# One-core graph attention with layer norm: biases by another queue, a size test on TensorE, and prologue work moved between engines

### Which function is being tuned?

```python
# x: 4096 x 128 float32, adj: 4096 x 4096 int32 (about 0.8% ones, diagonal set)
in_fts = W @ x.T
f1 = (w1 @ in_fts).T + b1
f2 = (w2 @ in_fts).T + b2
logits = f1 + f2.T
bias_mat = where(adj > 0, 0.0, -1e9)
coefs = softmax(leaky_relu(logits) + bias_mat, axis=-1)
out = layernorm(x + coefs @ x, axis=-1)
```

### What does the change do?

Five things are done. Both biases are added to f1 and none to f2: b1 and b2 are loaded by GpSimd's queue instead of ScalarE's into a column of two, and one TensorE product spreads their sum later in its order. VectorE no longer adds biases to f2, and leaves the sums of four columns of f2 to ScalarE, which also copies TensorE's part of f2 out of PSUM. ScalarE no longer squares x: TensorE multiplies the high part of the first table with itself (32 products of 128 x 128 by 128), VectorE takes the maximum, and the limits of the test are changed to fit. ScalarE scales the last chunk of the first table in VectorE's place. GpSimd computes the low parts of the two denominator columns in VectorE's place.

```diff
...
-        brow = sb("brow", [1, 2], F32)
-        vsb = sb("vsb", [P, D + 4], F32)
-        b12 = vsb[:, D + 2:D + 4]
+        brow = sb("brow", [2, 1], F32)
+        b12 = sb("b12", [P, 1], F32)
+        vsb = sb("vsb", [P, D + 2], F32)
...
             pool.wait_ge(ident_zero, 1)
             pool.affine_select(out=ident[:, :], in_=ident[:, :], compare_op=ALU.not_equal, fill=1.0,
                                base=0, pattern=[[-1, P]], channel_multiplier=1).then_inc(consts_ready, 1)
+            pool.dma_start(brow[0:1, :], b1.partition_broadcast(1)).then_inc(brow_in, 16)
+            pool.dma_start(brow[1:2, :], b2.partition_broadcast(1)).then_inc(brow_in, 16)
             pool.memset(same[:, :], 1.0).then_inc(same_step, 1)
             pool.memset(mhalf[:, :], -0.5)
             pool.memset(xeps[:, D:DV], LOW * TINY)
...
             pool.wait_ge(same_step, 2)
             pool.affine_select(out=same[:, :], in_=same[:, :], compare_op=ALU.is_ge, fill=0.0, base=SQ - 1,
                                pattern=[[SQ, A], [0, SQ]], channel_multiplier=-1).then_inc(consts_ready, 1)
+
+
+            for i, m in enumerate((1, 0)):
+                pool.wait_ge(den_hi[m], 1)
+                pool.tensor_scalar(dlow[:, m], btv[m][:, :, D], -LOW, None, ALU.mult).then_inc(den_step, 1)
+                pool.wait_ge(den_step, i + 1)
+                pool.wait_ge(cs_ready[m], 1)
+                pool.tensor_tensor(btv[m][:, :, DV + D], dlow[:, m], cs[:, m, :], ALU.add).then_inc(den_ready[m], 1)
 
 
             pool.wait_ge(f1_made, 2)
...
             pool.wait_ge(rng_step, 2)
             pool.tensor_tensor(rng[:, 1:2], rng[:, 1:2], gst[:, 2:3], ALU.add).then_inc(rng_step, 1)
             pool.tensor_scalar(rng[:, 0:1], rng[:, 0:1], F2_SPAN, None, ALU.is_le).then_inc(rng_step, 1)
-            pool.tensor_scalar(rng[:, 2:3], gst[:, 3:4], X_MAX ** 2, None, ALU.is_le).then_inc(rng_step, 1)
-            pool.tensor_scalar(rng[:, 3:4], gst[:, 3:4], X_MIN ** 2 * NK * D, None, ALU.is_ge).then_inc(rng_step, 1)
+            pool.tensor_scalar(rng[:, 2:3], gst[:, 3:4], (SCALE * X_MAX) ** 2, None, ALU.is_le).then_inc(rng_step, 1)
+            pool.tensor_scalar(rng[:, 3:4], gst[:, 3:4], (SCALE * X_MIN) ** 2 * N, None, ALU.is_ge).then_inc(rng_step, 1)
             pool.wait_ge(rng_step, 6)
             pool.tensor_scalar(rng[:, 1:2], rng[:, 1:2], F_ABS, None, ALU.is_le).then_inc(rng_step, 1)
             pool.tensor_tensor(rng[:, 2:3], rng[:, 2:3], rng[:, 3:4], ALU.mult).then_inc(rng_step, 1)
...
         def _(act):
             act.dma_start(wrow[0:1, :], w1).then_inc(w12_in, 16)
             act.dma_start(wrow[1:2, :], w2).then_inc(w12_in, 16)
-            act.dma_start(brow[:, 0:1], b1.partition_broadcast(1)).then_inc(brow_in, 16)
-            act.dma_start(brow[:, 1:2], b2.partition_broadcast(1)).then_inc(brow_in, 16)
             for h in range(BCH):
                 for a in range(A // 2, A):
                     load_x(act, a, h)
...
                 act.activation(xT[:, b * 512:(b + 1) * 512], ps[:, 4 + b % 2, :], ACT.Copy,
                                accum_out=xt8[:, b:b + 1]).then_inc(xT_ready, 1)
 
-            def square(h):
-                act.wait_ge(xl_in[h], 16 * A)
-
-                if h:
-                    act.wait_ge(squares_ready, h)
-                act.activation(junk[:, :], xl[:, h * CN * D:(h + 1) * CN * D], ACT.Square,
-                               accum_out=squares[:, h:h + 1]).then_inc(squares_ready, 1)
+            def f2_copy(i):
+
+                b = F2_PE[i]
+                bank, at = (0, F2_AT[0] + b * KB) if b < FIRST else (7, F2_AT[1] + (b - FIRST) * KB)
+                act.wait_ge(f1_made if b < FIRST else f2_made, 1)
+                act.activation(f2l[:, b * KB:(b + 1) * KB], ps[:, bank, at:at + KB], ACT.Copy).then_inc(f2l_act, 1)
+
+            def f2_sums(n0, n1):
+                act.wait_ge(xv_ready, 3)
+                for n in range(n0, n1):
+                    ins = act.activation(junk[:, (n - n0) * D:(n - n0 + 1) * D], xv[:, n * D:(n + 1) * D], ACT.Copy,
+                                         accum_out=f2l[:, n:n + 1])
+                ins.then_inc(f2l_act, 1)
+
+            def scale_first(n0, n1):
+
+                act.wait_ge(cs_ready[1], 1)
+                for n in range(n0, n1):
+                    h, i = n // CN, n % CN
+                    ins = act.activation(ybuf[:, h, i], xl_chunk(h)[:, i], ACT.Copy, scale=cs[:, 1, n:n + 1])
+                ins.then_inc(y1_act, 1)
 
             def scales(m, src):
 
...
                     act.wait_ge(y_act, h + 1)
                 elif m == 0:
                     act.wait_ge(y_ready[0], h - 1)
+                elif h == BCH - 1:
+                    act.wait_ge(y1_act, 2)
                 else:
                     act.wait_ge(y_ready[1], h + 1)
                 act.activation(btv[m][:, h * CN:(h + 1) * CN, 0:D], ybuf[:, h], ACT.Copy,
...
             xT_out(0)
             load_far(0, 0)
             xT_out(1)
-            square(0)
             load_far(1, 1)
             xT_out(2)
-            square(1)
+            f2_copy(0)
+            f2_sums(2 * CN, 2 * CN + KB)
+            f2_copy(1)
             load_far(2, 2)
-            xT_out(3)
+            act.wait_ge(b12_made, 1)
+            act.activation(b12[:, :], ps[:, 6, D + 2:D + 3], ACT.Copy).then_inc(b12_ready, 1)
             act.wait_ge(f2l_ready, 4)
+            act.wait_ge(f2l_act, 3)
             act.activation(de[:, :], f2l[:, :], ACT.Exp, scale=NEG_SLOPE).then_inc(exp_ready, 1)
             scales(1, de)
-            square(2)
+            xT_out(3)
+            scale_first(3 * CN, 3 * CN + KB)
             xT_out(4)
             act.wait_ge(f2b_ready, 1)
             act.wait_ge(nf1l_ready, 1)
...
             act.wait_ge(cast_done, 1)
             load_far(QT, 0)
             xT_out(7)
-            square(3)
+            scale_first(3 * CN + KB, NK)
             split_x(1, 2)
             signs(1, 1, between=lambda: split_x(1, 3))
             rows_out()
...
 
         @block.vector
         def _(dve):
-            def f2_products(i, n0, n1):
+            def f2_products(i, n0, n1, s0=None):
 
                 w = n1 - n0
+                s0 = n0 if s0 is None else s0
                 dve.wait_ge(xl_in[n0 // CN], 16 * A)
                 dve.tensor_tensor(xv.rearrange("p (n d) -> p n d", n=NK)[:, n0:n1, :],
                                   xl.rearrange("p (n d) -> p n d", n=NK)[:, n0:n1, :],
                                   vsb[:, None, 0:D].to_broadcast([P, w, D]), ALU.mult).then_inc(xv_ready, 1)
                 dve.wait_ge(xv_ready, i + 1)
-                dve.tensor_reduce(f2raw[:, n0:n1], xv.rearrange("p (n d) -> p n d", n=NK)[:, n0:n1, :], AX_X,
-                                  ALU.add).then_inc(f2raw_ready, 1)
-
-            def f2_biased(src, n0, n1):
-                dve.tensor_scalar(f2l[:, n0:n1], src, b12[:, 1:2], None, ALU.add).then_inc(f2l_ready, 1)
+                dve.tensor_reduce(f2l[:, s0:n1], xv.rearrange("p (n d) -> p n d", n=NK)[:, s0:n1, :], AX_X,
+                                  ALU.add).then_inc(f2l_ready, 1)
 
             def f2_rows():
 
...
                 dve.scalar_tensor_tensor(out=btv[m][:, part, DV:DV + D], in0=btv[m][:, part, 0:D], scalar=-LOW,
                                          in1=ybuf[:, h], op0=ALU.mult, op1=ALU.add).then_inc(table_ready[m], 1)
 
-            def low_den(m):
-                dve.wait_ge(den_hi[m], 1)
-                dve.scalar_tensor_tensor(out=btv[m][:, :, DV + D], in0=btv[m][:, :, D], scalar=-LOW, in1=cs[:, m, :],
-                                         op0=ALU.mult, op1=ALU.add).then_inc(den_ready[m], 1)
-
             def cast(t, c, q):
                 dve.wait_ge(nat_in[c], 16 * A * (q + 1))
                 dve.tensor_scalar(mn[:, c % 2], nat[:, c], 0, EDGE, ALU.is_gt, ALU.mult).then_inc(cast_done, 1)
...
             dve.wait_ge(w12_made, 1)
             dve.tensor_copy(w12[:, :], ps[:, 7, 256:258]).then_inc(w12_ready, 1)
             dve.wait_ge(v_made, 1)
-            dve.tensor_copy(vsb[:, :], ps[:, 6, 0:D + 4]).then_inc(vsb_ready, 1)
+            dve.tensor_copy(vsb[:, :], ps[:, 6, 0:D + 2]).then_inc(vsb_ready, 1)
             dve.wait_ge(vsb_ready, 1)
 
             f2_products(0, KB, 2 * KB)
             f2_products(1, 3 * KB, 4 * KB)
-            f2_products(2, 2 * CN, 3 * CN)
-            dve.wait_ge(f1_made, 1)
-            f2_biased(ps[:, 0, F2_AT[0]:F2_AT[0] + KB], 0, KB)
-            dve.wait_ge(f2raw_ready, 1)
-            f2_biased(f2raw[:, KB:2 * KB], KB, 2 * KB)
-            dve.wait_ge(consts_ready, 2)
-            spread_f1(0, 0, FIRST * KB, 0, 0)
+            f2_products(2, 2 * CN, 3 * CN, 2 * CN + KB)
             f2_products(3, 3 * CN, 4 * CN)
-            dve.wait_ge(f2_made, 1)
-            f2_biased(ps[:, 7, F2_AT[1]:F2_AT[1] + KB], 2 * KB, 3 * KB)
-            dve.wait_ge(f2raw_ready, 4)
-            f2_biased(f2raw[:, 3 * KB:], 3 * KB, NK)
```

(44 more changed lines are left out.)

### What does the profiler show before the change?

How to read it: one execution, slowest core, us unless ns; L and a number is a source line. 1 busy time by engine, 2 the same in 40 slices (tenths; PEclk the granted TensorE clock), 3 DMA queues, 4 the chain that set the end, 5 groups by cost and what they waited for, 6 DMA issues and landing times.

```text
span 273.8 us, 5925 instructions
## 1 busy us (share of the span) xinstructions
PE 257.2 (94%) x2163; PEld 223.8 (82%) x2163; DVE 244.6 (89%) x316; ACT 195.9 (72%) x285; POOL 64.0 (23%) x92
## 2 busy tenths in 40 slices
PE   2999969799999999999999999999999999999991
PEld 2989747688888888888888888888888888888880
DVE  1898999996998899999999999999999999999943
ACT  2669999939999999997499729982998196012140
POOL 2000045940000015201620063006300630063330
PEclk9999999999999999999999999999999999999999
DMA  6999999999999999999999999999999999501020
GB/s 188 275 294 314 321 323 284 263 260 314 329 326 327 328 327 326 346 345 328 316 331 342 327 302 230 339 315 314 293 347 326 320 238 341 143 0 38 1 60 19
DMA packets 22502, 73.64 MB, mean 269 GB/s; under 512 B 3030, under 2 KB 4184, under 8 KB 22488
## 3 DMA queue, kind: packets, MB, share of 16 engines
q1 hardware_dynamic: 11184, 35.17, 42.6%
q10 hardware_dynamic: 9960, 34.64, 41.4%
q0 software_dynamic: 1344, 3.67, 4.9%
HBM read 71.37 MB, written 2.10 MB: 268 GB/s over the span
## 4 chain that ended last, share of the span: by engine, by line
DVE 63%; DMA 12%; issue 10%; POOL 5%; ACT 5%; ACTq 1%; DVEq 1%; PE 0%; POOLq 0%
DVE mn L718 20%; DVE msk L731 11%; DVE mn L723 11%; DMA nat<-in_adj 11%; ACT sgn L462 4%; DVE post L839 3%; DVE ybt L854 2%; DVE bns L859 2%; DVE ntot L844 2%; DVE post L841 2%; DVE bt L708 2%; DVE post L702 2%; DMA msk<-in_x 1%; POOL ea L372 1%; DVE msk L736 1%
## 5 line engine op out<-in xcount | busy, mean ns | idle before, releaser
L1075 PE MATMUL ps<-bt,msk 128*128 128x258 f16 x2048 | 232.1, 274 | 4.5 <-DVE msk L731 2.8
L1075 PEld LDWEIGHTS ps<-bt,msk 128*128 128x128 fp8e5 x2048 | 200.6, 98 | 35.3 <-issue 4.1
L462 ACT ACTIVATE sgn<-f2b,nf1l 128x1024 int8<-128x1024 f32 x128 | 136.5, 1147 | 6.2 <-POOL flag L395 4.8
L718 DVE TENSOR_SCALAR mn<-nat 128x4096 int8<-128x4096 int32 x32 | 73.1, 2283 | 3.0 <-DMA nat<-in_adj 2.5
L402 POOL TENSOR_SCALAR nmr<-mv 128x4 f32<-128x4 f32 x7 | 12.8, 1834 | 141.1 <-DVE mv L863 141.1
L731 DVE STREAM_TRANSPOSE msk<-mn 128x1024 uint32<-128x1024 uint32 x32 | 39.8, 1245 | 2.6
L723 DVE SCALAR_TENSOR_TENSOR mn<-sgn,mn 128x1024 uint32<-128x1024 uint32 x32 | 39.2, 1225 | 3.3 <-ACT sgn L462 2.3
L591 ACT ACTIVATE ybt<-ybt,nmr,rstd 128x128 f32<-128x128 f32 x28 | 11.5, 483 | 33.2 <-POOL nmr L407 33.2
L584 ACT ACTIVATE post<-ps,ac 128x258 f32<-128x258 f32 x60 | 25.0, 471 | 14.1 <-PE ps L1075 14.1
L736 DVE TENSOR_SCALAR msk<-msk 128x1024 uint32<-128x1024 uint32 x32 | 22.2, 695 | 1.0
L413 POOL DMA_DIRECT2D out<-ybt x24 | 13.7, 570 | 16.3 <-ACT ybt L591 14.9
(11 more groups left out here) (109 smaller groups left out, 105.7 us busy)
## 6 DMA issues: line engine op xcount, KB each, us to landing
nat<-in_adj SPq DMA_DIRECT2D x64, 512.0 KB, 13.8
nat<-in_adj ACTq DMA_DIRECT2D x64, 512.0 KB, 16.3
xn<-in_x POOLq DMA_DIRECT2D x4, 512.0 KB, 19.8
out<-ybt POOLq DMA_DIRECT2D x24, 64.0 KB, 6.7
msk<-in_x SPq DMA_DIRECT2D x8, 128.0 KB, 3.8
msk<-in_x ACTq DMA_DIRECT2D x8, 128.0 KB, 4.5
out<-ybt SPq DMA_DIRECT2D x4, 64.0 KB, 1.8
out<-post SPq DMA_DIRECT2D x4, 32.0 KB, 1.6
```

The costliest lines, as they stand in the source:

```text
L462: ins = act.activation(sgn[:, c, g * JA:(g + 1) * JA], f2b[:, :], ACT.Sign, bias=nf1l[:, bass.ds(G * t + g, 1)], scale=-1.0)
L718: dve.tensor_scalar(mn[:, c % 2], nat[:, c], 0, EDGE, ALU.is_gt, ALU.mult).then_inc(cast_done, 1)
L1075: ins = pe.matmul(ps[:, 2 * c + m, 0:2 * DV], mask_f[c][m][:, n // KB, n % KB, :], btv[m][:, n, :], start=(n == 0), stop=(n == NK - 1))
```

### How long did it take before?

| | before |
|---|---|
| median of 3 runs | 275.73 us (275.19 to 277.98) |
| profiled execution, its own time | 275.53 us |
| its span | 273.8 us |
| TensorE busy | 257.2 us (94%) |
| VectorE busy | 244.6 us (89%) |
| ScalarE busy | 195.9 us (72%) |
| GpSimd busy | 64.0 us (23%) |
| HBM read, mean rate over the span | 71.37 MB, 268 GB/s with the writes |
| chain that ended last | VectorE 63%, DMA 12%, issue 10% |

### What was predicted before the run?

VectorE's prologue, GpSimd's flag and then the deciding adjacency tile stream were taken to bound the early part, VectorE alone from about 92 us. 275.7 less 0.5 for earlier x loads, plus or minus small shifts, gave 275.1 us, range 273.3 to 276.7.

### What happened to the run time?

The edit hardly moved the run time (-0.41%).

The changed kernel took 274.68 us (median of 21 runs, 273.73 to 275.38) against 275.73 us for the kernel before (median of 21, 274.35 to 277.98). The ratio is 0.9959, with a 95% interval of 0.9943 to 0.9975: about 1.1 us less. The profiled execution of the changed kernel was one of its slower ones, 275.19 us with a span of 273.5 us, so the two profiles stand only 0.34 us apart.

A forecast was written before the change was run, and what follows sets the result against it.

The forecast's parts named there:

- the one term of the sum, an earlier start of x: Head of ScalarE's queue: without its two bias loads, 0.26 us each or a little more, x loads about 0.5 us sooner.
- The step that was said to decide: Adjacency tile transfers bind from 60 to 92 us (DMA engines fully busy, 322 GB/s); afterwards VectorE alone sets the pace.
- up to about 2 us of loss would be hidden: Before VectorE's last tile wait at 90.60 us: losses up to about 2 us disappear, gains only lengthen the wait.
- The window from 60 to 92 us: Adjacency tile stream: DMA engines fully busy at 322 GB/s, while VectorE waits for tiles 2.5 us in three waits.
- The path that the prediction followed: VectorE's prologue, GpSimd's flag, then adjacency tile transfers bound the early part; after about 92 us VectorE alone sets the pace.
- The moved work: VectorE's prologue: 2.5 to 3 us removed, about half ahead of the first cast; gains become longer waits for the same transfer.
- The predicted reason: At the first cast, 22.33 us: it waits for its tile in any case, 0.87 us idle, absorbing VectorE's earlier gain.
- the new products as a cause of waits: Second statistics wait for TensorE's 32 products and ScalarE; in the slower case they hold things up 4 us together, giving 277.5 us.
- The flag: GpSimd's flag, for which ScalarE waits 4.78 us and VectorE 2.00 us: 0.3 to 0.8 us earlier, mostly lost later.

### Why the time came out as predicted, and the reason did not

**The time.** 275.1 us was forecast, most likely within 1% and a little faster (its terms, 275.7 less 0.5, make 275.2); 274.68 was measured, a ratio of 0.9959. The size and the side were right, and so was the one term of the sum, an earlier start of x, though it was too small. The step that was said to decide, what sets the end, was wrong. The number held in spite of it partly by luck: by the prediction's own account an earlier x passes through to the end on its path too, so the wrong path gave nearly the same sum.

**The main cause of the measured gain is the place of two four-byte loads.** Before, both biases were loaded at the head of ScalarE's queue and held its first x load back from 1.77 to 2.37 us. TensorE's first transposes of x then started at 6.65 and 6.77 us in the two kernels profiled with that order, and at 5.76 us on average in the six without. Put back alone, with the rest of the change kept, these loads cost the whole gain: the ratio went from 0.9959 to 1.001 (0.9983 to 1.0037). Left out of the kernel before, with none of the rest, they gave most of it: 0.9973 (0.9952 to 0.9994). Measured once more on another chip, the whole change had 0.9965 (0.9932 to 0.9999), and this wider interval does meet that of the kernel with the loads put back; so the cause rests on the times and on the starts in the profiles together. The prediction named this start as the one thing that could pass through, and gave it 0.5 us by the two issues. That term was too small: x arrived about 0.95 us earlier on average. Placed on ScalarE's queue behind its x loads, they left the kernel at 0.9978 (0.9948 to 1.0008), and the transposes started at 5.80 us. So the place more likely counts than the engine, but that interval does not settle it. The Trainium skill (DMA: Bandwidth & Descriptors, Rules for kernel authors) says that spreading loads over the issuing engines only saves sequencer issue time. The traces agree in part: ScalarE's first load of x was issued 0.60 us earlier, which is the two issues of 0.26 and 0.27 us with the gaps between them, but x arrived 0.95 us earlier on average, more than the issue time.

**The step that failed: that the transfers, and then VectorE alone from 92 us on, set the end.** In the profiles of both kernels TensorE does. Its 1,920 products from the third tile on run without a gap in exactly 214.96 us in both, and VectorE's last join waits for them (2.78 us before, 2.14 after). In the changed kernel's profile VectorE's waits for tiles grew from 2.5 to 4.6 us, its cast at 90.60 slipped to 91.96, and the kernel still ended earlier, by the 0.33 us by which the run of products had started earlier. The prediction also said that up to about 2 us of loss would be hidden. With 24 products more on TensorE the kernel took 277.16 us. That is 2.5 us more by the medians and 3.0 by the ratios, about the 2.68 us by which they lengthened the run, so no loss on TensorE was hidden. The window from 60 to 92 us that the prediction quoted for the transfers showed TensorE busy for 32.00 of 32.00 us, VectorE for 27.86, and the prediction read past it.

**The path that the prediction followed is a near second, and it reaches the end through SyncE's stores.** With 2.44 us more on VectorE the kernel rose to 276.39 us, a ratio of 1.0014 where the change has 0.9959: about 1.5 us showed. In that profile the products ended at 266.39 and VectorE reached its last join at 267.90. In the other profiles VectorE still waited there for TensorE, by 0.61 to 2.78 us. VectorE's own pace was as predicted: from its cast at 90.60 us before, and at 91.96 after, 171.4 and 171.3 us passed until SyncE issued the first stores at the end (261.97 and 263.23). These stores stand in one queue with the last ones. Where they began late, SyncE was still issuing earlier stores when the last rows were ready. This was so in the changed kernel's second profile, in the kernel before without its bias loads, and in the changed kernel with more on VectorE: SyncE's last issue ended 0.70, 0.69 and 0.95 us after ScalarE's, and the span ended 6.6, 6.6 and 8.4 us behind the products, not 6.0 to 6.1. So leaving out the bias loads let the products start 1.06 us earlier, and the span became only 0.5 us shorter. TensorE sets the last join in seven of the eight profiles, and the end of the span in five.

**The moved work.** The prediction gave it no lasting gain, since it would turn into a wait for the same transfer. On average that holds: the distance from the first transposes of x to the run of products was 45.98 and 46.06 us without it, and 45.36 to 46.69 us with it, 45.96 on average. The predicted reason holds in one of six profiles. In the first profile of the changed kernel the first cast waited 0.58 us for its tile and came 15.61 us behind the transposes, as without the moved work (15.56 and 15.63). In the five others with the moved work it did not wait and came 14.94 to 14.98 us behind them, a gain of 0.6 us. From the first cast to the run it is 30.42 or 30.43 us in five of the eight profiles. So in two of the five profiles with the gain it reached the run whole. In the three others it was lost again, and on ScalarE: with the loads put back ScalarE waited 0.63 us for a product of TensorE right behind its new products of the table with itself, and the rest took 31.17 us; with 24 products more it stood still for 0.79 us while one of its own issues of a load took 1.44 us, where the changed kernel's first profile has 0.68 (31.20 us); in the changed kernel's second profile it had such a stop of 0.79 us and a wait of 0.44 us for that product (31.75 us). The prediction had named the new products as a cause of waits. Why the first tile landed sooner in five profiles, and why two issues took longer, is open.

**The flag.** The prediction had it 0.3 to 0.8 us earlier. ScalarE went on behind it 1.10 us earlier in the first profile of the changed kernel, and at 59.47 (0.20 later than before) in the second. TensorE did not notice: its run goes through this time without a gap in both.

Still open: why x arrives 0.95 us earlier when only 0.6 us of issue is taken away. The first load of x took 3.94 us to land in the kernel before and 3.28 to 4.13 us in the profiles without bias loads ahead.

### What carries over to other kernels?

Look for the engine whose instructions run on without a gap up to the last wait, and ask what starts that run; a share of 32.00 of 32.00 us in a window is the first place to look, before the waits of another engine for its transfers. Then look at how close the next path comes, down to the queue of the last stores: a gain of 1.06 us on the first path here became 0.5 us at the end of the span. At the head of a kernel, put the loads that the first work needs ahead of those that are wanted later, however small: two four-byte loads cost about 1 us here. To find which of two engines sets the end, add a known amount of work to each: 2.68 us on one came out whole, 2.44 us on the other by a little over half.

### What did the runs show that I had not expected?

The run of 1,920 products took 214.96 us in six profiles of five different kernels, to the last digit, with starts from 51.16 to 52.80 us; only its start varied.

The two loads cost x more than their issue: ScalarE's x loads were issued 0.60 us later and the transposes started 0.95 us later on average.

The queue of stores at the end held up the last of them by 0.7 to 0.95 us in three of eight profiles, one of them of the changed kernel itself.

GpSimd's chain of small operations to the flag took different times in one and the same kernel: the flag's last operation started at 56.89 us in one profile of the changed kernel and at 57.66 us in the other, though x had arrived 0.76 us earlier in the second.
